# Decays of a state-space scan held in PSUM, one product for three low-rank outputs, and output products moved across a turn's border

**Profiler page.** How to read it: one execution, slowest core, us unless ns; L and a number is a source line. 1 busy time by engine, 2 the same in 40 slices (tenths; PEclk the granted TensorE clock), 3 DMA queues, 4 the chain that set the end, 5 groups by cost and what they waited for, 6 DMA issues and landing times. The chain is left out here.

```text
span 4948.7 us, 67398 instructions
## 1 busy us (share of the span) xinstructions
PE 4056.2 (82%) x21812; PEld 2789.7 (56%) x21812; DVE 3465.2 (70%) x4554; ACT 2544.4 (51%) x3413; POOL 2441.5 (49%) x1345
## 2 busy tenths in 40 slices
PE   3999999778888888888788888888888765559998
PEld 2776666454455555555455555555555443448887
DVE  4444444323999999999999999899999998811111
ACT  1777677413656556546556465465565533222222
POOL 1000000001466575575665765756756657558776
PEclk7999999888898988989888989898889866679999
DMA  2355556741111111111221111112112111048886
GB/s 88 100 158 169 164 168 188 233 131 50 45 62 62 51 57 51 68 52 52 67 60 52 63 60 53 50 52 71 54 53 63 39 30 37 22 149 219 219 222 170
DMA packets 320472, 464.36 MB, mean 94 GB/s; under 512 B 32521, under 2 KB 200714, under 8 KB 309754
## 3 DMA queue, kind: packets, MB, share of 16 engines
q1 hardware_dynamic: 278458, 340.21, 22.8%
q0 software_dynamic: 41664, 119.73, 9.1%
HBM read 364.39 MB, written 106.73 MB: 95 GB/s over the span
## 5 line engine op out<-in xcount | busy, mean ns | idle before, releaser
L1098 POOL TENSOR_TENSOR m_dBx<-dtx,m_B 128x1024 f32<-128x1024 f32 x512 | 1221.2, 2389 | 1075.1 <-DVE m_h L1360 1068.7
L1360 DVE TENSOR_TENSOR_SCAN m_h<-m_dA,m_dBx 128x1024 f32<-128x1024 f32 x512 | 1473.4, 2878 | 79.2 <-POOL m_dBx L1098 78.5
L1571 ACT ACTIVATE m_dA<-m_dt,A 128x511 f32<-128x511 f32 x1024 | 682.4, 714 | 1264.6 <-DVE m_h L1360 1263.3
L1808 PE MATMUL bank<-ident,m_h 128*128 128x128 f32 x4096 | 678.2, 312 | 516.1 <-DVE m_acc L1372 475.7
L1808 PEld LDWEIGHTS bank<-ident,m_h 128*128 128x128 f32 x4096 | 534.0, 160 | 758.9 <-DVE m_acc L1372 307.6
L1372 DVE SCALAR_TENSOR_TENSOR m_acc<-bank,m_CT,m_acc 128x512 f32<-128x512 f32 x960 | 664.0, 732 | 76.1 <-PE bank L1808 75.7
L1702 PE MATMUL bank<-f_xT,gu_w 128*128 128x512 f32 x1280 | 656.6, 662 | 3.4 <-issue 2.5
L1702 PEld LDWEIGHTS bank<-f_xT,gu_w 128*128 128x128 f32 x1280 | 264.6, 218 | 291.3 <-issue 291.3
L1051 POOL MEMSET half<- 128x4 f32 x1 | 0.1, 101 | 838.4 <-issue 838.4
L595 PE MATMUL t_bank<-t_T,t_V 128*16 128x128 f32 (+3 forms) x6144 | 397.7, 279 | 0.0
L2167 DVE TENSOR_TENSOR e_y_sum<-e_bank,e_w 128x512 f32<-128x512 f32 x71 | 49.1, 692 | 451.7 <-PE e_bank L2228 451.7
(11 more groups left out here) (222 smaller groups left out, 6309.7 us busy)
## 6 DMA issues: line engine op xcount, KB each, us to landing
m_B<-b_rows SPq DMA_DIRECT2D x256, 256.0 KB, 3.3
t_T<-pad_coefficients SPq DMA_DIRECT2D x192, 304.0 KB, 3.6
gu_w<-in_gu_w SPq DMA_DIRECT2D x160, 256.0 KB, 3.8
convolved<-t_result SPq DMA_DIRECT2D x96, 256.0 KB, 2.4
t_conv<-convolved SPq DMA_DIRECT2D x96, 256.0 KB, 3.9
gated<-t_gated SPq DMA_DIRECT2D x96, 256.0 KB, 3.6
f_h<-gated SPq DMA_DIRECT2D x16, 1536.0 KB, 8.5
out<-f_x SPq DMA_DIRECT2D x32, 512.0 KB, 4.5
```

What stands on the lines that cost most here:

```text
L1098: nc.gpsimd.tensor_tensor(m_dBx[:, part, :], dtx[:, part, :], m_B[:, n % 2, :].unsqueeze(1).to_broadcast([P, HALF, L]), ALU.mult)\
L1360: nc.vector.tensor_tensor_scan(h, a, b, 0.0, ALU.mult, ALU.add).then_inc(scanned, 1)
L1571: last = nc.scalar.activation(m_dA[:, j, 1:], m_dt[r][:, j, 1:], ACT.Exp, scale=A[:, j, n:n + 1])
L1808: last = nc.tensor.transpose(ph.psum("h", n, i)[:, j * P:(j + 1) * P], m_h[n % 2][:, j, i * P:(i + 1) * P], ident[:, :])
```

**Starting point.**

| | us |
|---|---|
| kernel before, median of 3 runs | 4948.42 |
| the profiled execution | 4951.37 |
| its span | 4948.7 |
| VectorE busy | 3465.2 (70%) |
| TensorE busy | 4056.2 (82%) |
| ScalarE busy | 2544.4 (51%) |
| GpSimd busy | 2441.5 (49%) |
| TensorE's mean granted clock, share of full | 0.88 |

**Reference program.**

```python
x_and_res = x @ W_in                       # 256 -> 2 * 512
xs = silu(causal_conv(x_and_res[..., :512], 4 taps))
x_dbl = xs @ W_x                           # 512 -> 64 + 16 + 16
dt_r, Bm, Cm = x_dbl[..., :64], x_dbl[..., 64:80], x_dbl[..., 80:]
dt = softplus(dt_r @ W_dt + b_dt)
dA = exp(einsum('bld,dn->bldn', dt, -exp(A_log)))   # 16 states n per channel d
dBx = einsum('bld,bln->bldn', dt, Bm) * xs[..., None]
# over the 512 rows: h = dA_t * h + dBx_t ;  y_t = einsum('bdn,bn->bd', h, C_t)
out = ((y + xs * D) * silu(res)) @ W_out
...
u_conv @ o_w + o_b                         # end of the first block: 768 -> 256
```

**Modification.** Decays: ScalarE writes each tile's decays (512 rows) into one of two PSUM banks, and VectorE scans tile by tile from there, 64 scans of 512 in place of 32 scans of 1024. The decays of a half turn are made in the half turn just ahead; before, a half turn's decays went to an SBUF buffer for all four tiles and were made two half turns ahead. The ring for other products shrinks from six banks to four. The products for the step rows (64), B (16) and C (16) become one product of 96 rows; C is turned by four transposes in place of sixteen small products. The two output products of a sequence's first block are issued in half turns 30 and 31 of the preceding turn in place of half turns 0 and 1 of its own, and the load of their input one state earlier.

```diff
-        pt = Products(sem, "pt", bank[0:6],
-                      [("o", 0), ("o", 1), ("xc", 0), ("xc", 1), ("out", 0), ("out", 1), ("xc", 2),
+        pt = Products(sem, "pt", bank[0:4],
+                      [("xc", 0), ("xc", 1), ("out", 0), ("out", 1), ("xc", 2),
...
-        ph = Products(sem, "ph", bank[6:8],
+        ph = Products(sem, "ph", bank[4:6],
...
+        decay_bank = bank[8 - RING_A:]
...
             def scan(seq, n, q):
-                at = (seq * N + n) * 2
-                rows = slice(q * HALF, (q + 1) * HALF)
-                dve.wait_ge(dA_done, at + q + 1)
-                dve.wait_ge(dBx_done, at + q + 1)
-                h, a, b = (v[:, rows, :].rearrange("p j t -> p (j t)") for v in (m_h[n % 2], m_dA, m_dBx))
-                nc.vector.tensor_tensor_scan(h, a, b, 0.0, ALU.mult, ALU.add).then_inc(scanned, 1)
+                dve.wait_ge(dBx_done, (seq * N + n) * 2 + q + 1)
+                for j in range(q * HALF, (q + 1) * HALF):
+                    k = n * NB + j
+                    dve.wait_ge(dA_done, seq * N * NB + k + 1)
+                    nc.vector.tensor_tensor_scan(m_h[n % 2][:, j, :], decay_bank[k % RING_A][:, :], m_dBx[:, j, :], 0.0,
+                                                 ALU.mult, ALU.add).then_inc(scanned, 1)
...
-            def decays(seq, r, n, q, first):
-                if not first:
-                    act.wait_ge(scanned, (seq * N + n - 1) * 2 + q + 1)
+            def decay(seq, r, k, first):
+
+                if k >= RING_A:
+                    act.wait_ge(scanned, seq * N * NB + k - RING_A + 1)
...
-                for j in range(q * HALF, (q + 1) * HALF):
-                    last = nc.scalar.activation(m_dA[:, j, 1:], m_dt[r][:, j, 1:], ACT.Exp, scale=A[:, j, n:n + 1])
-                last.then_inc(dA_done, 1)
+                nc.scalar.activation(decay_bank[k % RING_A][:, :], m_dt[r][:, j, :], ACT.Exp, scale=A[:, j, n:n + 1])\
+                    .then_inc(dA_done, 1)
...
-                        if n + 1 < N:
-                            if s:
-                                decays(t - 2, r, n + 1, q, False)
-                        elif b:
-                            decays(t - 1, 1 - r, 0, q, not s)
                         at = 2 * n + q
+                        if s:
+                            for k in range(2 * at + RING_A, min(2 * at + RING_A + 2, N * NB)):
+                                decay(t - 2, r, k, False)
...
-                    for j in range(NB):
-                        last = nc.tensor.matmul(pt.psum("CT")[:, i * N:(i + 1) * N],
-                                                m_xs[r][:, j, i * P:(i + 1) * P], x_w[:, j, RK + N:RK + 2 * N],
-                                                start=(j == 0), stop=(j == NB - 1))
+                    last = nc.tensor.transpose(pt.psum("CT")[:, i * 2 * N:(i + 1) * 2 * N],
+                                               bc_rows[:, i * P:(i + 1) * P], ident[0:2 * N, 0:2 * N])
...
-                    if at == 0:
-                        run(a, ("o", 0), outputs, t, 0)
-                    if at == 1:
-                        run(a, ("o", 1), outputs, t, 1)
...
-                        run(b, ("dtr",), low_rank, t, 1 - r, "dtr", RK, 0)
+                        run(b, ("low",), low_rank, t, 1 - r, "low", RK + 2 * N, 0)
...
-                        run(b, ("bc",), low_rank, t, 1 - r, "bc", N, RK)
+                        run(b, ("CT",), weights_C, t)
...
+                        run(a and more(t), ("o", 0), outputs, t, 0)
+                    if at == 31:
+                        run(a and more(t), ("o", 1), outputs, t, 1)
```

More of the change, by code:

```diff
@@ L646, with __init__ @@
 HALF = NB // 2
+RING_A = 2
 class Products:
-    def __init__(self, sem, name, banks, order):
+    def __init__(self, sem, name, banks, order, ahead=0):
         self.ready = sem(f"{name}_ready")
@@ L662, in __init__ @@
         self.uses = uses
+        self.ahead = ahead
     def psum(self, *key):
@@ L673, in before @@
         _, bank, nth = self.place[key]
-        return seq * self.uses[bank] + nth + 1
+        return (seq + self.ahead) * self.uses[bank] + nth + 1
     def wait_read(self, engine, seq, *key):
@@ L680, in done @@
     def done(self, seq, *key):
-        return seq * self.total + self.place[key][0] + 1
+        return (seq + self.ahead) * self.total + self.place[key][0] + 1
 class Steps:
@@ L791, in mixtures_and_scan @@
         parts_rest = m_xc[64:64 + 2 * E0, NB - 1, TAPS - 1:]
-        b_rows = m_xc[0:N, 0, TAPS - 1:]
+        bc_rows = m_xc[0:2 * N, 0, TAPS - 1:]
         m_xs = [sb(f"m_xs{r}", [P, NB, L]) for r in range(2)]
@@ L796, in mixtures_and_scan @@
         dtx = sb("dtx", [P, NB, L])
-        m_dA = sb("m_dA", [P, NB, L])
-        picks_f = m_dA[64:64 + 3 * E0, 0:2, :].rearrange("p a (b n) -> p (a b) n", n=P)
         m_dBx = sb("m_dBx", [P, NB, L])
+        picks_f = m_dBx[64:64 + 3 * E0, 0:2, :].rearrange("p a (b n) -> p (a b) n", n=P)
         m_h = [sb(f"m_h{r}", [P, NB, L]) for r in range(2)]
@@ L826, in mixtures_and_scan @@
                          ("g", 5), ("up", 5), ("fT", 1), ("g", 6), ("up", 6), ("comb", 0),
-                         ("dtr",), ("comb", 1), ("logits", 1), ("g", 7), ("up", 7), ("comb", 2),
-                         ("bc",), ("comb", 3), ("ranks",), ("g", 8), ("up", 8), ("comb", 4), ("dt", 0), ("comb", 5),
-                         ("g", 9), ("up", 9), ("dt", 1), ("comb", 6), ("comb", 7), ("dt", 2), ("CT",), ("dt", 3)]
+                         ("low",), ("comb", 1), ("logits", 1), ("g", 7), ("up", 7), ("comb", 2),
+                         ("CT",), ("comb", 3), ("ranks",), ("g", 8), ("up", 8), ("comb", 4), ("dt", 0), ("comb", 5),
+                         ("g", 9), ("up", 9), ("dt", 1), ("comb", 6), ("comb", 7), ("dt", 2), ("dt", 3)]
                       + [("down", i) for i in range(NT)]
-                      + [("res", j) for j in range(NB)] + [("mxT", 0), ("mxT", 1)])
+                      + [("res", j) for j in range(NB)] + [("mxT", 0), ("mxT", 1), ("o", 0), ("o", 1)], ahead=1)
+        early = [("o", 0), ("o", 1)]
         def states(n):
             return [("h", n, i) for i in range(NT)]
-        ph = Products(sem, "ph", bank[6:8],
+        ph = Products(sem, "ph", bank[4:6],
                       [key for n in range(N) for key in states(n)] + [("y", j) for j in range(NB)])
+        decay_bank = bank[8 - RING_A:]
         entered = sem("entered")
@@ L874, in mixtures_and_scan @@
         dt_done = sem("dt_done")
-        dA_zero = sem("dA_zero")
+        dtr_copied = sem("dtr_copied")
         dtx_done = sem("dtx_done")
@@ L992, in store_b @@
             def store_b(seq, r):
-                pt.wait_read(sp, seq + 1, "bc")
+                pt.wait_read(sp, seq + 1, "low")
                 sp.sem_inc(passed, 1)
-                sp.dma_start(b_dram[r, :, :], b_rows).then_inc(b_stored, 16)
+                sp.dma_start(b_dram[r, :, :], bc_rows[0:N, :]).then_inc(b_stored, 16)
             def load_b(seq, r, n, first):
@@ L1019, in turn @@
                             next_gate_up(t, j)
-                    if b and n == 9:
+                    if b and n == 8:
                         store_b(t - 1, 1 - r)
+                    if a and n == 13 and more(t):
+                        sp.wait_ge(pt.ready, pt.done(t, "down", NT - 1))
+                        load_gated(t + 1)
                     if a and n == 14:
-                        if more(t):
-                            sp.wait_ge(pt.ready, pt.done(t, "down", NT - 1))
-                            load_gated(t + 1)
                         store_x2(t)
@@ L1057, in _ @@
             pool.wait_ge(pick_set, 2)
-            nc.gpsimd.memset(m_dA[:, :, 0:1], 0.0).then_inc(dA_zero, 1)
             def rstd(n, seq):
@@ L1095, in inputs @@
                 if not first:
-                    pool.wait_ge(scanned, (seq * N + n - 1) * 2 + q + 1)
+                    pool.wait_ge(scanned, (seq * N + n - 1) * NB + (q + 1) * HALF)
                 part = slice(q * HALF, (q + 1) * HALF)
@@ L1152, in _ @@
         def _(dve):
-            for p in (pt, ph):
-                for f in p.freed:
-                    dve.sem_inc(f, 1)
+            for f in ph.freed:
+                dve.sem_inc(f, 1)
+            for i, f in enumerate(pt.freed):
+                dve.sem_inc(f, pt.uses[i] + 1 - sum(pt.place[key][1] == i for key in early))
             dve.sem_inc(rows_free, 1)
@@ L1283, in add_o @@
                     dve.wait_ge(x_in, 16 * (seq + 1))
-                dve.wait_ge(pt.ready, pt.done(seq, "o", k))
+                dve.wait_ge(pt.ready, pt.done(seq - 1, "o", k))
                 tiles = f0_x[:, 2 * k:2 * k + 2, :].rearrange("p i e -> p (i e)")
@@ L1301, in enter_statistics @@
                 for k in range(2):
-                    pt.wait_read(dve, seq, "o", k)
+                    pt.wait_read(dve, seq - 1, "o", k)
                 statistics(f0, seq)
@@ L1485, in _ @@
             act.wait_ge(pad_set, 1)
```

(72 more changed lines are left out.)

**Predicted.** VectorE was taken to set the pace, busy 186.31 of 200 us in the middle stage. About 0.47 us times 512 half turns gave 240 us, less 40% for waits left 150 us: 4800 us, 4710 to 4900.

**After the run.** Change in run time: -3.5%.

The changed kernel takes 4773.91 us (median of 4 runs, 4771.98 to 4777.04) against 4949.95 us for the kernel before in the same session: a ratio of 0.9646, 95% interval 0.9631 to 0.966, or 176 us.

What follows compares the result with a forecast made beforehand.

Steps and rivals of the forecast that it cites:

- a scan with one operand in PSUM does not wait for GpSimd: Middle stage: two SBUF operands make VectorE wait for GpSimd; a scan whose decays lie in PSUM should not.
- that term: VectorE's scans: up to 608 ns off each half turn, about 0.47 us left after added cost, times 512, 240 us.
- the second instruction: Scans of each half turn: fixed cost of a second instruction, estimated at 0.1 to 0.15 us.
- 40% would be lost to other waits: VectorE's path: 40% of the 240 us let go to waits on TensorE and ScalarE, leaving 150 us.
- the waits that the forecast named: VectorE tied closer to TensorE by the ring of four banks; scans held up by ScalarE's other work and waits.
- Decays that come late: Scans: decays come one half turn ahead, so ScalarE's other work and its waits can hold a scan up.
- the forecast's other outcome: Each half turn waits for one 714 ns decay: 365 us cost against 240 gained, about 5070 us; slower had chance 0.10.
- the shared product and the transposes of C relieve TensorE a little: TensorE, middle stage: these two parts of the change lighten its work a little; no size given.
- TensorE's mean share: Middle stage: TensorE busy 170 of 200 us, close to setting the pace once VectorE has shed 8%.
- the output products only move: TensorE: moving the output products gives it no relief; no size given.

**Why the prediction was right, and where it was off.**

The forecast was 4800 us, 4710 to 4900; measured were 4773.91 us, 176 us less than the kernel before. The main cause is that scans whose decays lie in PSUM no longer wait for GpSimd, which took 280 us off VectorE's busy time. Most of that became time only because the products for C also left a stretch of the turn in which TensorE is full. With either undone nearly the whole gain goes (182 us and 131 us), so the two prices overlap and are not to be added. Point by point:

**The main cause, as forecast: a scan with one operand in PSUM does not wait for GpSimd.** With nothing changed but the place of the two decay tiles, SBUF in place of PSUM, the kernel took 4956.15 us, 182 us more, and a scan of 512 took 1571 ns on average in place of 1208. The page "SBUF — State Buffer" of the Trainium skill, section "Who interferes with whom", states the rule behind it: a VectorE instruction with two SBUF inputs contends with a GpSimd instruction that reads SBUF, and one with at most one SBUF input, outside the two-port modes, does not. The traces agree: 1187 to 1225 ns for every scan from PSUM, up to 5359 ns for one of the same size from SBUF. Of the scans from SBUF the 408 that began while a GpSimd tensor operation ran took 2125 ns on average, the other 616 took 1204 and none over 1259; from PSUM 449 began that way and took 1210.

**The size of that term was a little low.** The forecast took 608 ns off each half turn, gave back 0.1 to 0.15 us for the second instruction, an estimate that it took from no row, and came to 240 us in all. The scans' busy time fell by 280 us: a pair takes 2.33 us where an undisturbed scan of 1024 took 2.27, so the second instruction costs about 0.06 us.

**That 40% would be lost to other waits came out right by luck.** The forecast gave no working for that share. VectorE was freed of 296 us and the span fell by 178, so 118 us, 40%, were lost; but that is an average over unlike parts. In the 13 middle turns VectorE was freed of 232 us and the time fell by 89, so over 60% was lost. In the last two turns, where TensorE is busy 193 of 361 us, nothing was: VectorE was freed of 52 us and the time fell by 62. Of the waits that the forecast named, those on TensorE's side came: VectorE's idle time ahead of accumulations, waiting for transposed states, rose by 149 us (76.1 to 225.1). Decays that come late were feared too, but over the whole run scans waited 40.8 us for ScalarE; the forecast's other outcome, about 5070 us with a decay waited for at full length in each half turn, did not come near.

**The step that failed: "the shared product and the transposes of C relieve TensorE a little".** With the three products back as they were, the kernel took 4905.1 us, 131 us more, nearly three quarters of the whole gain. The forecast priced them as work, and as work they are small: the sixteen products for C, put back where the kernel after has its transposes (half turn 16), gave 4779.5 us. Put back where they stood before (half turn 21) they gave 4906.72 us. What counts is the move from half turn 21 to 16, which the description of the change does not name and the forecast does not price. The forecast looked at TensorE's mean share, 170 of 200 us, and not at the half turns from 21 on. There, with the sixteen in half turn 21, TensorE is busy 25.00 of 25.00 us at 0.65 of its full clock, and the trace of the kernel before already showed it (span in us, TensorE's busy us behind the comma, its granted clock third from the end):

```profile
2910.00:2930.00 20.00, 20.00 (x91) 16.46 (x91) 15.81 (x15) 12.75 (x20) 16.83 (x9) 0.74 0.08 27
```

So the change moved C out of a stretch in which TensorE, not VectorE, sets the pace. With the decays in PSUM and the sixteen left there, the kernel was only 39 us better than before (4945.76 to 4906.72), and its 13 middle turns took 2574 us against 2540 before: the gain lay in the other turns alone. With C moved and the decays in SBUF it took 4919.88 us with six banks for the other products, 32 us less than before, and 4956.15 with four.

**That the output products only move was right.** With them back in their own turn the kernel took 4785.2 us; the intervals of the two ratios overlap. VectorE's waits moved two half turns with the products.

**What stays open:** how much of the 118 us is the ring of four banks, and how much TensorE's speed. With SBUF decays, four banks in place of six cost 36 us. In the kernel with PSUM decays no further bank was free, and it was not tried. Nor was the kernel before with nothing but C moved, or with nothing but its decays in PSUM.

**What to carry to other kernels.**

Where a VectorE instruction shows long durations only while GpSimd runs, look at how many of its operands lie in SBUF; moving one to PSUM, which ScalarE could write here, took the wait away at the cost of two banks. Before that, find the stretches in which the next engine has no slack: sixteen small products that stood in one cost 127 us more than the same products five half turns earlier, where they were all but free. Judge a freed engine's gain stretch by stretch, since TensorE's mean share of 85% hid a stretch at 100%.

**What the runs showed of the hardware that was not expected.**

GpSimd was held up by the scans as well, and far beyond its large products. Groups of GpSimd between 1360 and 4100 us, kernel before:

```profile
L1106 POOL DMA_INDIRECT token<-rows_in,rows_at x110 | 195.6, 1778 | 25.5 <-issue 23.7
L1087 POOL TENSOR_TENSOR dtx<-m_dt,m_xs 128x1024 f32<-128x1024 f32 x28 | 121.1, 4347 | 0.0
...
L1063 POOL TENSOR_SCALAR f_shifted<-f_moments 128x4 f32<-128x4 f32 x27 | 56.2, 2082 | 2.3
```

The same groups with decays in PSUM:

```profile
L1109 POOL DMA_INDIRECT token<-rows_in,rows_at x116 | 127.2, 1097 | 30.8 <-issue 24.8 <-DVE m_h L1363 4.6
L1090 POOL TENSOR_TENSOR dtx<-m_dt,m_xs 128x1024 f32<-128x1024 f32 x30 | 70.2, 2364 | 0.0
...
L1066 POOL TENSOR_SCALAR f_shifted<-f_moments 128x4 f32<-128x4 f32 x28 | 6.2, 223 | 2.4
```

An operation on four elements per partition took 2082 ns on average before and 223 after; the issue of an indirect DMA 1778 and 1097 ns. GpSimd's busy time fell by 313 us over the run (2441.5 to 2128.3) on the same work, so nearly all of it was waiting that the profile counts as busy. The place of the decays accounts for 181 of the 313: with nothing but the two decay tiles back in SBUF, GpSimd was busy 2309.0 us, the small operation took 1015 ns and the DMA issue 1381. The rest fell between the kernel before and that one, whose scans are half as long; that the length is the reason was not tried by itself.

And two GpSimd products in a row kept a scan from SBUF waiting through both. In the kernel with the decay tiles in SBUF one GpSimd product ran from 2916.24 to 2918.43 and the next from 2918.38 to 2920.73. A scan of 512 begun at 2916.47 ended at 2921.82, 1.09 us past the end of the second product, although it had been waiting 1.9 us when that one began. Fifteen scans of that kernel took as long, 5.33 to 5.36 us.
